# Stacked layer-0 tile for two chunks, a second DVE tile per chunk, smaller first loads: a compressed-interaction kernel

## The chip, the cores and the metric

The kernel runs on one core of a Trainium2 chip. The metric is the device time of one execution in microseconds (us). The engines are named as in the profile: PE is TensorE, DVE is VectorE, ACT is ScalarE, POOL is GpSimd, SP is the engine that issues the transfers.

## The reference

For x of 512 samples with 32 fields of 32 dimensions, three layers of a compressed interaction network:

```python
h = x
for i, (W, b) in enumerate(zip(Ws, bs)):          # W0 128 x 32*32, W1 128 x 64*32, W2 1 x 64*32
    z = relu(einsum('bhd,bmd,ohm->bod', h, x, W.reshape(O, H, F)) + b[None, :, None])
    if i < n_layers - 1:
        h, direct = z[:, :O // 2], z[:, O // 2:]  # 64 hidden rows and 64 direct rows
    else:
        direct = z
    directs.append(direct)
out = concatenate(directs, axis=1).sum(-1)        # 512 x 129
```

All is float32.

## The kernel before

The 512 x 32 columns (sample, dimension) are cut into 32 chunks of 512. For a chunk, the products h*x are formed in SBUF as tiles of 128 rows by 512 columns, and PE multiplies them by weight tiles of 128 x 128, adding up in one PSUM bank.

Layer 0 uses that h is x: products of fields m and m+s for shifts s of 0 to 16 are enough. Four shifts lie in a tile, so 16 shifts take four tiles (granule 0), and shift 16, which has only 16 different products, lies in a fifth tile, the stack: 32 rows in each of three copies, which hold the high part for w's high part, the high part for w's low part, and the low part. Layer 1 has 16 tiles, in granules 1 to 4 of four tiles. Granules 1 and 3 use the near tiles of x (`xn`, four tiles, beside `X4`, the plain fields, and the stack's fields), granules 2 and 4 the far ones (`xf`). Granules 1 and 2 multiply by `h1[0]`, granules 3 and 4 by `h1[1]`. In the loop over chunks, every engine does in chunk i granule 0 of layer 0 of chunk i + 1 first, and then granules 1 to 4 of layer 1 of chunk i.

A tile goes through PE in one of two ways. Either it is multiplied as f32, in two instructions. Or it is split: ACT copies it to `hi` in the rounded fp32r type (line 515), POOL takes `lo = prod - hi` (line 505), and PE does three fp32r matmuls, hi by w_hi, hi by w_lo, lo by w_hi (lines 257, 258, 270). `SPLIT = (3, 2, 3, 2, 3)` says how many of a granule's four tiles are split that way. In granule 3 one more tile is split with DVE in POOL's place: DVE multiplies three tiles into SBUF (line 372) and the fourth into a PSUM bank `prod_d` (line 378), ACT makes `hi_d` of it (line 520), and DVE makes `lo_d` (line 385, lines 262 to 266 on PE).

The order on each engine is that of the program, and semaphores join them. In chunk i of the steady part (numbers as in the granules):

- DVE: product 0; product for the stack (line 450, into `spare`); product 1; product 2; `stack_lo` (line 419); in odd chunks the reduction of `direct` (line 424); product 3 and `prod_d`; product 4; `lo_d`; in odd chunks `use_u` (lines 433 and 435). A product waits for a place in a ring of five, that is for PE to be done with the granule five before.
- ACT: two copies from layer 0 into `h1[0]` (line 535); `hi` 0; four copies into `h1[1]` (line 540); the stack's copy (line 524); layer 0's direct rows (line 546); `hi` 1; `hi` 2; the copy of the plain fields of chunk i + 2 to PSUM (line 569); `hi` 3 and `hi_d`; leaving layer 1 of the chunk before (lines 556 and 561); `hi` 4.
- POOL: `lo` of granules 0 to 4.
- PE: granules 0 to 4, in even chunks the matmuls of layer 2 behind granule 3 (line 305).

DVE's part, the core of it, with `make_lo_d` at its place:

```python
multiply(number(i, j), fields, h1[:, which, :], dve_split(i, j))
if dve_split(i, j):
    multiply_d(i, fields, h1[:, which, :])
if i and j == DVE_GRANULE + 1:
    make_lo_d(i)
if 0 < i < last and j == 2:
    make_stack_lo(i)
if i % 2 and j == 2:
    ...
    sum_direct(i // 2, slice(0, P) if i > 1 else slice(0, HALF))
```

In the opening, layer 0 of chunks 0 and 1 is done as f32 tile by tile from loads in parts, and w1's low parts are made by POOL in two halves (line 499).

Of the kernel before, what the change touches and what calls it, by code (L numbers as in the profile page):

```python
# [11 lines left out]
P = 128  # L12
FIELDS = 32
# [23 lines left out]
OPENING_SPLIT = ((0, 0, 2, 2, 2), (3, 2, 2, 2, 3))  # L37

CLOSING_SPLIT = (0, 3, 3, 3, 3)
# [4 lines left out]
DVE_GRANULE = 3  # L44
DVE_TILES = 1
# [4 lines left out]
def dve_split(i, j):  # L50
    return DVE_TILES if i and j == DVE_GRANULE else 0
# [7 lines left out]
def cin_kernel(nc, x_near, x_far, x_cols, w0_straight, w0_mirrored, b0, w1, b1, w2, b2, ident, pick_b, out):  # L59
# [18 lines left out]
    with ExitStack() as ctx:  # L78
# [33 lines left out]
        hi_d = sb("hi_d", [P, DVE_TILES, CHUNK], F32R)  # L112
        lo_d = sb("lo_d", [P, DVE_TILES, CHUNK], F32R)
        stack = sb("stack", [3 * FIELDS, CHUNK], F32R)
# [16 lines left out]
        prod_d = psum("prod_d", [P, DVE_TILES, CHUNK])  # L131

        w0_loaded = [sem(f"w0_loaded{part}") for part in range(2)]
# [18 lines left out]
        lo_d_ready = sem("lo_d_ready")  # L152
        stack_prod_ready = sem("stack_prod_ready")
# [27 lines left out]
        def _(sp):  # L181
# [40 lines left out]
            load_far(1)  # L222
            load_xt(0)
# [3 lines left out]
            for i in range(chunks):  # L227
                if i + XN_RING <= last:
                    sp.wait_ge(prod_ready, number(i, 3) + 1)
                    if i:  # L230
                        sp.wait_ge(prod_d_ready, i)
                    load_near(i + XN_RING)
                if i + XF_RING <= last:
                    sp.wait_ge(prod_ready, number(i, 4) + 1)
                    load_far(i + XF_RING)
                if i % 2 and 3 <= i and (i - 3) // 2 + 2 < pairs:
                    p = (i - 3) // 2
                    sp.wait_ge(v_ready, p + 1)
                    load_xt(p + 2)
# [5 lines left out]
        def _(pe):  # L245
            def contract(i, j, acc, w, w_hi, w_lo, closes):
# [12 lines left out]
                if parts_d:  # L259
                    pe.wait_ge(hi_d_ready, i)  # L260
                    for t in range(parts_d):
                        pe.matmul(acc[:, :], w_hi[whole + t], hi_d[:, t, :], start=False, stop=False)  # L262
                        pe.matmul(acc[:, :], w_lo[whole + t], hi_d[:, t, :], start=False, stop=False)  # L263
                    pe.wait_ge(lo_d_ready, i)
                    for t in range(parts_d):
                        pe.matmul(acc[:, :], w_hi[whole + t], lo_d[:, t, :], start=False, stop=False)  # L266
# [18 lines left out]
            def opening(i, acc):  # L285

                for t in range(GROUP):
                    if i == 0 and t < 2:
                        pe.wait_ge(w0_summed, t + 1)
# [5 lines left out]
                pe.wait_ge(stack_prod_ready, i + 1)  # L295
                pe.matmul(acc[:, :], w0a[0:FIELDS, GROUP, :], first_stack[:, :], start=False,  # L296
# [23 lines left out]
            for i in range(chunks):  # L320
# [3 lines left out]
                elif i < last:  # L324
# [42 lines left out]
        def _(dve):  # L367
# [7 lines left out]
            def multiply_d(i, fields, by):  # L375
                if i > 1:
                    dve.wait_ge(lo_d_ready, i - 1)
                dve.tensor_tensor(prod_d[:, :, :], fields[:, GROUP - DVE_TILES:, :],
                                  by.unsqueeze(1).broadcast_to([P, DVE_TILES, CHUNK]), ALU.mult).then_inc(prod_d_ready, 1)

            def make_lo_d(i):
                dve.wait_ge(hi_d_ready, i)
                if i > 1:
                    dve.wait_ge(granule_done, number(i - 1, DVE_GRANULE) + 1)
                dve.tensor_tensor(lo_d[:, :, :], prod_d[:, :, :], hi_d[:, :, :].bitcast(F32),  # L385
# [11 lines left out]
            def opening(i):  # L397

                for t in range(GROUP):
                    if t == 0:  # L400
                        dve.wait_ge(opening_loaded[2 * i], 16)
                    elif i == 0 and t < GROUP - 1:
# [5 lines left out]
                    if i == 0 and t == 0:  # L408
                        sum_w0(1, slice(1, T0))
                if i:  # L410

                    dve.wait_ge(granule_done, 1)
                dve.tensor_tensor(first_stack[:, :], xn[0:FIELDS, i, STACK, :], xn[0:FIELDS, i, X4, :],
                                  ALU.mult).then_inc(stack_prod_ready, 1)

            def make_stack_lo(i):
                dve.wait_ge(stack_hi_ready, i)
                rows = slice(2 * FIELDS, 3 * FIELDS)
# [71 lines left out]
        def _(pool):  # L490
            pool.wait_ge(w_hi_ready, 1)
            pool.tensor_tensor(w0_lo[:, :, :], w0a[:, 0:SPLIT[0], :], w0_hi[:, 0:SPLIT[0], :].bitcast(F32),
                               ALU.subtract).then_inc(w_lo_ready, 1)
            for i in range(chunks):
                for j in range(i == last, GRANULES):
                    if i == 0 and j in (2, 3):
                        some = slice((j - 2) * T1 // 2, (j - 1) * T1 // 2)
                        pool.wait_ge(w_hi_ready, j)
                        pool.tensor_tensor(w1_lo[:, some, :], w1s[:, some, :], w1_hi[:, some, :].bitcast(F32),  # L499
                                           ALU.subtract).then_inc(w_lo_ready, 1)  # L500
# [8 lines left out]
        def _(act):  # L509
            def make_hi(i, j):  # L510
# [153 lines left out]
```

## Time and profile before

| what | value |
| --- | --- |
| median of 3 executions | 525.31 us (525.24 to 526.82) |
| the profiled execution | 525.03 us |
| its span | 523.1 us |
| granted TensorE clock | 0.999 of full speed |
| PE busy | 508.2 us (97%) |
| POOL busy | 479.0 us (92%) |
| DVE busy | 459.2 us (88%) |
| ACT busy | 446.1 us (85%) |
| DMA | 88.40 MB, mean 169 GB/s |

The span is the time from the first to the last instruction in the profile. It is 1.9 us shorter than the execution's own time. Busy time is the time in which an engine has an instruction under way; consecutive instructions can overlap by some hundredths of a microsecond. A wait is put down to what released it.

### The profile page before, as it was taken

How to read it: one execution, taken by the hardware profiler on the slowest of the kernel's cores; microseconds unless marked ns; L12 is line 12 of the kernel's file. 1: busy time of each engine (PE TensorE's matmuls, PEld its weight loads, DVE VectorE, ACT ScalarE, POOL GpSimd, SP SyncE). 2: the span in 40 equal slices, each digit the busy share in tenths (PEclk: the TensorE clock that was granted, in tenths of full speed). 3: DMA queues.
4: the chain of work that ended last, by engine and by line, in shares of the span. 5: the costliest groups of instructions: out<-in, count | busy, mean ns of one | idle time of the engine just before them, and what ended most of it. 6: DMA issues, size and time to landing. Idle time of an engine off the chain costs nothing.

```text
span 523.1 us, 5439 instructions
## 1 busy us (share of the span) xinstructions
PE 508.2 (97%) x1890; PEld 346.3 (66%) x1890; DVE 459.2 (88%) x346; ACT 446.1 (85%) x542; POOL 479.0 (92%) x164
## 2 busy tenths in 40 slices
PE   3989999999999999999999999999999999999996
PEld 1356766767667676766767676677666767676674
DVE  4899898989989899998989999999898989999762
ACT  1789989898998989889898998989899898998951
POOL 0399999999999999999999999999999999999991
PEclk9999999999999999999999999999999999999999
DMA  7945555342555424455433455534355542442000
GB/s 268 415 198 202 202 212 200 138 165 111 208 202 210 184 96 158 177 211 202 171 154 107 192 202 211 200 112 159 143 211 202 203 165 91 178 187 91 0 1 20
DMA packets 13850, 88.40 MB, mean 169 GB/s; under 512 B 2176, under 2 KB 4608, under 8 KB 5760
## 3 DMA queue, kind: packets, MB, share of 16 engines
q1 hardware_dynamic: 13824, 88.06, 43.6%
q8 instruction: 15, 0.25, 0.2%
q14 instruction: 11, 0.09, 0.1%
HBM read 87.79 MB, written 0.26 MB: 168 GB/s over the span
## 4 chain that ended last, share of the span: by engine, by line
PE 95%; ACT 1%; DMA 1%; issue 1%; DVE 1%; POOL 0%; SPq 0%; DVEq 0%; ACTq 0%
PE acc L252 31%; PE acc L270 18%; PE acc L257 18%; PE acc L258 18%; PE u L305 3%; PE acc L266 1%; PE acc L263 1%; PE acc L262 1%; PE acc L333 1%; DMA xn<-in_x_near 1%; PE acc L294 1%; ACT h L540 0%; POOL w_lo L499 0%; DVE prod L406 0%; ACT h L535 0%
## 5 line engine op out<-in xcount | busy, mean ns | idle before, releaser
L505 POOL TENSOR_TENSOR lo<-prod,hi 128x1536 fp32r<-128x1536 f32 (+1 forms) x157 | 473.2, 3062 | 12.7 <-ACT hi L515 12.7
L515 ACT ACTIVATE hi<-prod 128x1536 fp32r<-128x1536 f32 (+1 forms) x157 | 202.7, 1309 | 38.1 <-DVE prod L372 35.9
L257 PE MATMUL acc<-hi,w_hi 128*128 128x512 f32 x407 | 222.9, 548 | 0.0
L372 DVE TENSOR_TENSOR prod<-xf,h 128x2048 f32<-128x2048 f32 x64 | 146.3, 2286 | 24.7 <-PE acc L270 22.4
L252 PE MATMUL acc<-prod,w1s 128*128 128x512 f32 x328 | 162.6, 595 | 2.2 <-issue 1.3
L258 PE MATMUL acc<-hi,w_lo 128*128 128x512 f32 x407 | 160.3, 394 | 0.0
L372 DVE TENSOR_TENSOR prod<-xn,h 128x2048 f32<-128x2048 f32 x64 | 129.7, 2026 | 7.1 <-PE acc L270 3.9
L270 PE MATMUL acc<-lo,w_hi 128*128 128x512 f32 x407 | 120.3, 395 | 0.0
L257 PEld LDWEIGHTS acc<-hi,w_hi 128*128 128x128 f32 x407 | 76.7, 189 | 48.3 <-issue 35.5
L258 PEld LDWEIGHTS acc<-hi,w_lo 128*128 128x128 f32 x407 | 76.7, 189 | 48.1 <-issue 37.4
L270 PEld LDWEIGHTS acc<-lo,w_hi 128*128 128x128 f32 x407 | 77.0, 189 | 18.5
L540 ACT ACTIVATE h<-acc,b0s 32x512 f32<-32x512 f32 x124 | 80.0, 645 | 3.1
L252 PEld LDWEIGHTS acc<-prod,w1s 128*128 128x128 f32 x328 | 60.4, 189 | 31.8 <-issue 20.3
L372 DVE TENSOR_TENSOR prod<-xn,fields 128x2048 f32<-128x2048 f32 x30 | 68.5, 2283 | 3.7 <-PE acc L333 3.6
L535 ACT ACTIVATE h<-acc,b0s 64x512 f32<-64x512 f32 x62 | 40.4, 651 | 8.8 <-PE acc L296 7.3
L252 PE MATMUL acc<-prod,w0a 128*128 128x512 f32 x60 | 30.6, 591 | 0.0
L556 ACT ACTIVATE h<-acc,b1s 64x512 f32<-64x512 f32 (+1 forms) x33 | 21.9, 666 | 7.9 <-PE acc L270 7.5
L385 DVE TENSOR_TENSOR lo_d<-prod_d,hi_d 128x512 fp32r<-128x512 f32 x31 | 21.2, 685 | 2.0 <-ACT hi_d L520 1.9
L561 ACT ACTIVATE direct<-acc,b1s 64x512 f32<-64x512 f32 x31 | 21.3, 686 | 0.9 <-DVE sums L424 0.2
L546 ACT ACTIVATE direct<-acc,b0s 64x512 f32<-64x512 f32 x31 | 21.3, 688 | 0.8
L424 DVE TENSOR_REDUCE sums<-direct 128x32 f32<-128x1024 f32 (+2 forms) x18 | 20.9, 1160 | 1.2 <-ACT direct L561 0.7
L419 DVE TENSOR_TENSOR stack<-spare,stack 32x512 fp32r<-32x512 f32 x30 | 20.6, 688 | 0.9
(51 smaller groups left out, 270.4 us busy)
## 6 DMA issues: line engine op xcount, KB each, us to landing
xn<-in_x_near SPq DMA_DIRECT2D x30, 1536.0 KB, 6.4
xf<-in_x_far SPq DMA_DIRECT2D x32, 1024.0 KB, 6.7
xn<-in_x_near SPq DMA_DIRECT2D x4, 512.0 KB, 5.8
xt<-in_x_cols SPq DMA_DIRECT2D x16, 128.0 KB, 6.1
xn<-in_x_near SPq DMA_DIRECT2D x1, 1024.0 KB, 9.5
w1s<-in_w SPq DMA_DIRECT2D x2, 512.0 KB, 10.7
out<-w0b_res SPq DMA_DIRECT2D x1, 258.0 KB, 2.8
w0a<-in_w_straight SPq DMA_DIRECT2D x1, 256.0 KB, 3.8
```

What stands on the lines that cost most here:

```text
L252: mm = pe.matmul(acc[:, :], w[t], prod[:, place, t, :], start=closes[0] and t == parts, stop=closes[1] and not parts and t == GROUP - 1)
L257: pe.matmul(acc[:, :], w_hi[t], hi[:, place, t, :], start=False, stop=False)
L258: pe.matmul(acc[:, :], w_lo[t], hi[:, place, t, :], start=False, stop=False)
L270: mm = pe.matmul(acc[:, :], w_hi[t], lo[:, place, t, :], start=False, stop=closes[1] and t == parts - 1)
L372: dve.tensor_tensor(prod[:, n % RING, 0:whole, :], fields[:, 0:whole, :], by.unsqueeze(1).broadcast_to([P, whole, CHUNK]), ALU.mult).then_ ...
L505: pool.tensor_tensor(lo[:, place, some, :], prod[:, place, some, :], hi[:, place, some, :].bitcast(F32), ALU.subtract).then_inc(lo_ready, 1)
L515: act.activation(hi[:, n % RING, some, :], prod[:, n % RING, some, :], ACT.Copy).then_inc(hi_ready, 1)
L535: act.activation(h1[half * HALF:(half + 1) * HALF, 0, :], acc[0:HALF, :], ACT.Relu, bias=b0s[0:HALF, :]).then_inc(h1_ready, 1)
L540: act.activation(h1[q * FIELDS:(q + 1) * FIELDS, 1, :], acc[of, :], ACT.Relu, bias=b0s[of, :]).then_inc(h1_ready, 1)
L546: act.activation(direct[0:HALF, i % 2 * CHUNK:(i % 2 + 1) * CHUNK], u[HALF:P, :] if i == 1 else acc0[HALF:P, :], ACT.Relu, bias=b0s[HALF:P ...
L556: act.activation(h2[i % 2 * HALF:(i % 2 + 1) * HALF, some], acc[0:HALF, some], ACT.Relu, bias=b1s[0:HALF, :]).then_inc(h2_ready, 1)
L561: act.activation(direct[HALF:P, i % 2 * CHUNK:(i % 2 + 1) * CHUNK], acc1[HALF:P, :], ACT.Relu, bias=b1s[HALF:P, :]).then_inc(direct1_ready, 1)
```

## The change

The stack's tile holds 16 rows of each of two chunks, so it is made once for a pair of chunks. Its fields come in a transfer of their own, `x_pair`, into `xp` (96 rows by two factors by 512), and no longer as a sixth tile of `xn`. One factor is copied to PSUM by ACT (`copy_pair`, in even chunks behind granule 3), DVE multiplies in place in `spare` (odd chunks), and then come the stack's copy and `stack_lo` as before, in odd chunks alone. W0 has two tiles for it, one for each chunk of the pair, with zeros for the other chunk's rows.

Granule 1 gets a DVE tile as well. `prod_d` stays one PSUM bank, which granule 1 and granule 3 use in turn; `hi_d` and `lo_d` have two places. The `lo_d` of granule 1 stands behind product 2.

In the opening, the first loads are smaller and in another order (w0 in three parts, b0 behind chunk 1's tiles), chunk 0 has one split tile in granule 1, and w1's low parts are made in quarters for which PE waits one by one. In the last chunk POOL's part of granule 1 goes from three tiles to two.

The core of the diff:

```diff
-OPENING_SPLIT = ((0, 0, 2, 2, 2), (3, 2, 2, 2, 3))
-CLOSING_SPLIT = (0, 3, 3, 3, 3)
+OPENING_SPLIT = ((0, 1, 2, 2, 2), (3, 2, 2, 2, 3))
+CLOSING_SPLIT = (0, 2, 3, 3, 3)
-DVE_GRANULE = 3
-DVE_TILES = 1
+DVE_GRANULES = (1, 3)
 def dve_split(i, j):
-    return DVE_TILES if i and j == DVE_GRANULE else 0
+    return int(i > 0 and j in DVE_GRANULES)
...
 load_near_part(0, 0, NEAR + 1, opening_loaded[0])
 load_w0(0, slice(0, 1))
-load_w0(1, slice(1, T0))
-load_near_part(0, NEAR + 1, NEAR + 3, opening_loaded[1])
-load_near_part(0, NEAR + 3, NEAR_TILES, xn_loaded[0])
-sp.dma_start(b0s[:, :], b0).then_inc(b0_loaded, 16)
+load_near_part(0, NEAR + 1, NEAR + 2, opening_loaded[1])
+load_w0(1, slice(1, 3))
+load_near_part(0, NEAR + 2, NEAR_TILES, xn_loaded[0])
+load_w0(2, slice(3, T0))
+load_pair(0, slice(0, FIELDS))
 load_near_part(1, 0, NEAR + 1, opening_loaded[2])
 load_near_part(1, NEAR + 1, NEAR_TILES, xn_loaded[1])
+sp.dma_start(b0s[:, :], b0).then_inc(b0_loaded, 16)
...
-            def multiply_d(i, fields, by):
+            def multiply_d(i, j, fields, by):
+                d = dve_number(i, j)
+                if d > 1:
+                    dve.wait_ge(lo_d_ready, d - 1)
+                dve.tensor_tensor(prod_d[:, :], fields[:, GROUP - 1, :], by, ALU.mult).then_inc(prod_d_ready, 1)
+
+            def make_lo_d(i, j):
+                dve.wait_ge(hi_d_ready, dve_number(i, j))
                 if i > 1:
+                    dve.wait_ge(granule_done, number(i - 1, j) + 1)
+                dve.tensor_tensor(lo_d[:, dve_place(j), :], prod_d[:, :], hi_d[:, dve_place(j), :].bitcast(F32),
                                   ALU.subtract).then_inc(lo_d_ready, 1)
...
                 if 0 < i < last:
                     layer0(number(i, 0), i + 1)
-                    rows = slice(0, 3 * FIELDS)
-                    dve.tensor_tensor(spare[rows, :], xn[rows, (i + 1) % XN_RING, STACK, :], fields4[rows, :],
+                if i % 2 and i < last:
+                    p = (i + 1) // 2
+                    dve.wait_ge(pair_ready, p)
+                    dve.wait_ge(xp_loaded, 16 * (p + 1))
+                    dve.tensor_tensor(spare[0:STACKED, :], spare[0:STACKED, :], xp[:, 1, :],
                                       ALU.mult).then_inc(stack_prod_ready, 1)
...
                     if dve_split(i, j):
-                        multiply_d(i, fields, h1[:, which, :])
-                    if i and j == DVE_GRANULE + 1:
-                        make_lo_d(i)
-                    if 0 < i < last and j == 2:
-                        make_stack_lo(i)
+                        multiply_d(i, j, fields, h1[:, which, :])
+                    if i % 2 and i < last and j == 2:
+                        make_stack_lo((i + 1) // 2)
+                    if i and j - 1 in DVE_GRANULES:
+                        make_lo_d(i, j - 1)
...
+            def copy_pair(p):
+                act.wait_ge(xp_loaded, 16 * (p + 1))
+                if p > 1:
+                    act.wait_ge(stack_lo_ready, p - 1)
+                act.activation(spare[0:STACKED, :], xp[:, 0, :], ACT.Copy).then_inc(pair_ready, 1)
...
+                    if i % 2 == 0 and i + 2 < last and j == (4 if i == 0 else 3):
+                        copy_pair(i // 2 + 1)
```

## Rows read from the trace of the kernel before

**Rows 1.** The page: busy us (share of the span) xinstructions of each engine.
```profile
PE 508.2 (97%) x1890; PEld 346.3 (66%) x1890; DVE 459.2 (88%) x346; ACT 446.1 (85%) x542; POOL 479.0 (92%) x164
```

**Rows 2.** Windows: busy time of each engine in one pair of chunks.
```profile
257.38:288.55 31.17, 31.17 (x119) 21.64 (x118) 28.58 (x23) 28.07 (x35) 30.23 (x11) 1.00 0.45 173
```

**Rows 3.** Waits: engine, line, waited for: us in total, times, longest us.
```profile
ACT hi L515 <- DVE prod L372: 35.9, 46, 1.3
...
DVE prod L372 <- PE acc L270: 26.3, 52, 1.2
...
DVE lo_d L385 <- ACT hi_d L520: 1.9, 2, 1.4
```

**Rows 4.** Timeline of PE, first rows of granules 1, 2, 3 and layer 2: start, length.
```profile
272.52 1.88 PE L252 MATMUL acc<-prod,w1s 128*128 128x512 f32 x4
...
275.64 1.02 PE L252 MATMUL acc<-prod,w1s 128*128 128x512 f32 x2
...
278.58 1.02 PE L252 MATMUL acc<-prod,w1s 128*128 128x512 f32 x2
...
281.54 1.00 PE L305 MATMUL u<-w2s,h 128*128 128x64 f32 x8
```

**Rows 5.** Timeline of the opening, all engines.
```profile
20.05 2.29 DVE L372 TENSOR_TENSOR prod<-xf,h 128x2048 f32<-128x2048 f32 x1 [0.47 <-DMA xf<-in_x_far]
...
26.04 2.39 POOL L499 TENSOR_TENSOR w_lo<-w1s,w_hi 128x1024 fp32r<-128x1024 f32 x1
...
28.53 1.96 PE L252 MATMUL acc<-prod,w1s 128*128 128x512 f32 x4 [1.34 <-issue]
...
29.11 1.47 ACT L515 ACTIVATE hi<-prod 128x1536 fp32r<-128x1536 f32 x1
```

**Rows 6.** Timeline of DVE in two odd chunks, the second being the last chunk.
```profile
250.75 1.22 DVE L424 TENSOR_REDUCE sums<-direct 128x32 f32<-128x1024 f32 x1
252.00 1.75 DVE L372 TENSOR_TENSOR prod<-xn,h 128x1536 f32<-128x1536 f32 x1
...
257.31 0.41 DVE L433 TENSOR_TENSOR v<-u,xt 128x256 f32<-128x256 f32 x1
...
258.09 2.28 DVE L372 TENSOR_TENSOR prod<-xn,fields 128x2048 f32<-128x2048 f32 x1
...
498.57 1.74 DVE L372 TENSOR_TENSOR prod<-xn,h 128x1536 f32<-128x1536 f32 x1
...
500.83 2.28 DVE L372 TENSOR_TENSOR prod<-xf,h 128x2048 f32<-128x2048 f32 x1
```

**Rows 7.** Timeline of ACT from granule 3 to the fields' copy a chunk later.
```profile
268.84 1.04 ACT L515 ACTIVATE hi<-prod 128x1024 fp32r<-128x1024 f32 x1
269.91 0.60 ACT L520 ACTIVATE hi_d<-prod_d 128x512 fp32r<-128x512 f32 x1
...
273.47 1.33 ACT L535 ACTIVATE h<-acc,b0s 64x512 f32<-64x512 f32 x2
275.14 1.49 ACT L515 ACTIVATE hi<-prod 128x1536 fp32r<-128x1536 f32 x1 [0.35 <-DVE prod L372]
...
279.25 0.58 ACT L524 ACTIVATE stack<-spare 96x512 fp32r<-96x512 f32 x1
...
280.57 2.44 ACT L515 ACTIVATE hi<-prod 128x1024 fp32r<-128x1024 f32 x2
283.03 0.60 ACT L569 ACTIVATE fields<-xn 128x512 f32<-128x512 f32 x1
```

**Rows 8.** Lines by form, POOL: xcount | busy us, mean ns | idle before.
```profile
L505 POOL TENSOR_TENSOR lo<-prod,hi 128x1536 fp32r<-128x1536 f32 x93 | 325.1, 3515 | 1.1 <-ACT hi L515 1.1
L505 POOL TENSOR_TENSOR lo<-prod,hi 128x1024 fp32r<-128x1024 f32 x64 | 153.7, 2404 | 11.5 <-ACT hi L515 11.5
```

**Rows 9.** Timeline of the end.
```profile
515.34 0.87 PE L270 MATMUL acc<-lo,w_hi 128*128 128x512 f32 x3
516.25 0.76 DVE L479 TENSOR_SCALAR direct<-acc,b1s 64x512 f32<-64x512 f32 x1 [10.35 <-PE acc L270]
```

More of the change, by code:

```diff
@@ L111, in cin_kernel @@
         lo = sb("lo", [P, RING, MOST, CHUNK], F32R)
-        hi_d = sb("hi_d", [P, DVE_TILES, CHUNK], F32R)
-        lo_d = sb("lo_d", [P, DVE_TILES, CHUNK], F32R)
-        stack = sb("stack", [3 * FIELDS, CHUNK], F32R)
+        hi_d = sb("hi_d", [P, len(DVE_GRANULES), CHUNK], F32R)
+        lo_d = sb("lo_d", [P, len(DVE_GRANULES), CHUNK], F32R)
+        xp = sb("xp", [STACKED, 2, CHUNK])
+        stack = sb("stack", [STACKED, CHUNK], F32R)
         h2 = sb("h2", [P, CHUNK])
@@ L130, in cin_kernel @@
         h1 = psum("h1", [P, 2, CHUNK])
-        prod_d = psum("prod_d", [P, DVE_TILES, CHUNK])
-        w0_loaded = [sem(f"w0_loaded{part}") for part in range(2)]
+        prod_d = psum("prod_d", [P, CHUNK])
+        w0_loaded = [sem(f"w0_loaded{part}") for part in range(3)]
         w1_loaded = [sem(f"w1_loaded{half}") for half in range(2)]
@@ L235, in _ @@
                     load_far(i + XF_RING)
+                if i % 2 and (i + 3) // 2 < pairs:
+                    sp.wait_ge(stack_prod_ready, (i + 3) // 2)
+                    load_pair((i + 3) // 2, slice(0, STACKED))
                 if i % 2 and 3 <= i and (i - 3) // 2 + 2 < pairs:
@@ L259, in contract @@
                 if parts_d:
[L260 to L266, printed above, removed]
+                    d, at = dve_number(i, j), dve_place(j)
+                    pe.wait_ge(hi_d_ready, d)
+                    pe.matmul(acc[:, :], w_hi[whole], hi_d[:, at, :], start=False, stop=False)
+                    pe.matmul(acc[:, :], w_lo[whole], hi_d[:, at, :], start=False, stop=False)
+                    pe.wait_ge(lo_d_ready, d)
+                    pe.matmul(acc[:, :], w_hi[whole], lo_d[:, at, :], start=False, stop=False)
                 if parts:
@@ L408, in opening, with make_stack_lo @@
                     if i == 0 and t == 0:
[L409 to L418, printed above, removed]
+                        sum_w0(1, slice(1, 3))
+                    if i == 0 and t == 2:
+                        sum_w0(2, slice(3, T0))
+            def make_stack_lo(p):
+                dve.wait_ge(stack_hi_ready, p)
+                rows = slice(2 * FIELDS, STACKED)
                 dve.tensor_tensor(stack[rows, :], spare[rows, :], stack[rows, :].bitcast(F32),
@@ L492, in _ @@
             pool.tensor_tensor(w0_lo[:, :, :], w0a[:, 0:SPLIT[0], :], w0_hi[:, 0:SPLIT[0], :].bitcast(F32),
-                               ALU.subtract).then_inc(w_lo_ready, 1)
+                               ALU.subtract).then_inc(w0_lo_ready, 1)
             for i in range(chunks):
                 for j in range(i == last, GRANULES):
[L496 to L500, printed above, removed]
+                    if i == 0 and j in (1, 3):
+                        pool.wait_ge(w_hi_ready, 2 + j // 2)
+                        for quarter in range(j - 1, j + 1):
+                            some = slice(quarter * GROUP, (quarter + 1) * GROUP)
+                            pool.tensor_tensor(w1_lo[:, some, :], w1s[:, some, :], w1_hi[:, some, :].bitcast(F32),
+                                               ALU.subtract).then_inc(w1_lo_ready, 1)
                     if not split(i, j):
@@ L620 @@
     rotated = [(lane + 4 * t + quadrant) % fields for t in range(ROT)]
-    near = np.stack([lane] + rotated[:GROUP] + [(lane + fields // 2) % fields], axis=1)
+    near = np.stack([lane] + rotated[:GROUP], axis=1)
     far = np.stack(rotated[GROUP:], axis=1)
@@ L624 @@
     x_far = np.ascontiguousarray(chunked[:, far]).reshape(-1, GROUP * CHUNK)
+    half = fields // 2
+    both = chunked.reshape(-1, 2, 2, half, CHUNK).transpose(0, 3, 2, 1, 4)
+    both = both.transpose(0, 3, 1, 2, 4).reshape(-1, fields, 2 * CHUNK)
+    x_pair = np.ascontiguousarray(np.tile(both, (1, 3, 1))).reshape(-1, 2 * CHUNK)
     w0 = np.asarray(L0_rec_W0).reshape(P, fields, fields)
@@ L628 @@
     mirrored = np.zeros((P, T0, P), w0.dtype)
-    for s in range(17):
-        m = np.arange(fields if s < 16 else fields // 2)
-        for copy in range(3 if s == 16 else 1):
-            rows = (s % 4 + copy) * fields + m
-            straight[rows, s // 4] = w0[:, m, (m + s) % fields].T
-            if s:
-                mirrored[rows, s // 4] = w0[:, (m + s) % fields, m].T
+    for s in range(16):
+        m = np.arange(fields)
+        rows = s % 4 * fields + m
+        straight[rows, s // 4] = w0[:, m, (m + s) % fields].T
+        if s:
+            mirrored[rows, s // 4] = w0[:, (m + s) % fields, m].T
+    m = np.arange(half)
+    for chunk in range(2):
+        for copy in range(3):
+            rows = copy * fields + chunk * half + m
+            straight[rows, GROUP + chunk] = w0[:, m, m + half].T
+            mirrored[rows, GROUP + chunk] = w0[:, m + half, m].T
     w1_all = np.asarray(L0_rec_W1).reshape(P, HALF, fields)
     w1 = np.zeros((P, T1, P), w1_all.dtype)
-    for j, (which, half) in enumerate(LAYER1):
+    for j, (which, far_tiles) in enumerate(LAYER1):
         for t in range(GROUP):
             h = lane + fields * ((quadrant + which) % 2)
-            w1[:, j * GROUP + t] = w1_all[:, h, rotated[half * GROUP + t]].T
+            w1[:, j * GROUP + t] = w1_all[:, h, rotated[far_tiles * GROUP + t]].T
     w2 = np.zeros((2, HALF, 2, fields), np.asarray(L0_rec_W2).dtype)
```

95 lines of the change are left out of this document (55 added, 40 removed).

## The prediction

> **What bounds the kernel now.** I read the page's busy times first [rows 1]: TensorE is busy 508.2 of 523.1 us, GpSimd (POOL) 479.0, VectorE (DVE) 459.2, ScalarE (ACT) 446.1. One engine is full, and three others have 8 to 15% left. Then the stretch of one pair of chunks [rows 2]: 31.17 us, all of them TensorE's. A pair takes 31.17 us as long as the others keep up, and POOL (30.23), DVE (28.58) and ACT (28.07) do. The list of waits [rows 3] shows how: DVE waits for TensorE (26.3 us: a place of the ring of five products has to come free), ACT waits for DVE (35.9 us), and TensorE waits for neither of them in the steady part. DVE's wait for `hi_d` is only 1.9 us in two places, so the dependency that goes the other way, from ACT back to DVE, costs nothing today. The reader should keep that row in mind, since the change adds a second dependency of that kind in each chunk.
>
> **The change on TensorE.** Per chunk one more tile goes the split way (three fast matmuls) and not the full f32 way. The granules can be laid off in [rows 4]: the granule with two f32 tiles lasts from 272.52 to 275.64, 3.12 us; the one that already has a DVE tile lasts from 278.58 to 281.54, 2.96 us. Granule 1 becomes like the latter, so 0.16 us less. That holds in chunks 1 to 30, and chunk 0 gets one split tile more; in the last chunk a POOL tile is only exchanged for a DVE tile. 31 x 0.163 = 5.1 us less on TensorE, or 30.84 us a pair.
>
> **The change in the opening.** The first loads are smaller and w1's low parts come in quarters. Before, TensorE starts granule 3 of chunk 0 at 28.53, after POOL's second half of w1's low part (26.04 to 28.43) [rows 5]. The quarter that it needs would end near 26.4, and then POOL's own low part of that granule, near 30.0, is what comes last; I get the granule's end 1.2 us earlier. Bounds: nothing, and the whole 2.1 us. The spare bytes (a tile less of chunks 0 to 2) bring the transfer for which DVE waits at 20.05 about 0.65 us forward.
>
> **The change's work on the other engines.** POOL: unchanged but for 1.1 us less in the last chunk. DVE, per chunk: the product is cut in two (1.75 + 0.69 against 2.29, +0.15), one more `lo_d` (0.69), and of the two stack instructions (0.69 each) only half are left (-0.69): +0.15 us. ACT, per chunk: one more `hi_d` (+0.60) [rows 7]; half a stack copy is saved and half a copy of the pair's fields is added, which cancel. The pair's copy (96 rows, SBUF to PSUM) isn't in the trace; the nearest rows are the stack's copy at 0.58 and the fields' at 0.60 [rows 7], and I take 0.56 start to start, with 0.5 and 0.6 as its bounds. The product in place in `spare` is taken at the 0.69 of the other 512-wide ones. So the sums of work are: TensorE 30.84 a pair, POOL 30.2, ACT 30.1 (without waits), DVE 28.9. By sums alone nothing passes TensorE. The order decides otherwise.
>
> **Where the new wait lies.** After the change DVE does in chunk i: product 0, [odd: stack product], product 1 in two parts, product 2, [odd: `stack_lo`], `lo_d` of granule 1, [odd: reduction of `direct`], product 3 in two parts, product 4, `lo_d` of granule 3, [odd: `use_u`]. The new `lo_d` needs ACT's new `hi_d`. ACT comes to that late: first it has the six copies out of layer 0, `hi` 0, direct, [odd: stack], `hi` 1. In the trace ACT starts `hi` 1 at 280.57 [rows 7], and with 1.07 for it and 0.60 for `hi_d` that one would end at 282.2. Behind the waiting `lo_d` stands product 3, and ACT needs that for `hi` 3. That closes a loop which has neither TensorE nor the ring in it, and no buffering can hide it. Call X the end of `hi_d` of granule 1, and go round.
>
> From an odd chunk to the even one:
> - DVE: 0.03 to start, `lo_d` 0.61 (its 0.69 less the 0.08 by which the next one overlaps, as 1.75 + 0.69 take 2.26 from 498.57 to 500.83), reduction to product 3 1.25, product 3 1.75 [rows 6], 0.03 across: `hi` 3 starts at X + 3.67. ACT's own work behind `hi_d`, which is `hi` 2 and the fields' copy, ends at X + 2.0. ACT stands still for 1.6 us.
> - ACT from `hi` 3 to `hi` 0: 268.84 to 273.47 is 4.63, and two copies 1.35 [rows 7], thus X + 9.65. But DVE's product 0 comes at 3.67 - 1.78 (product 3's start) + 2.26 (498.57 to 500.83) + 2.20 (product 4, 2.28 less 0.08) + 0.61 + 0.78 (257.31 to 258.09) + 2.28 [rows 6] = 10.03, and `hi` 0 starts at X + 10.06.
> - `hi` 0 to `hi` 1: 275.14 to 280.57 is 5.43 with the stack's copy, 4.82 without. Then 1.07 + 0.60. Round: **16.55 us**.
>
> From an even chunk to the odd one: no reduction, `hi` 3 at 0.03 + 0.61 + 1.75 + 0.03 = 2.42; 5.98 to `hi` 0 and 0.56 for the pair's copy; 5.43 with the stack's copy, 1.67. Round: **16.06 us**.
>
> Does DVE come first? Behind an odd X it has 0.64 + 1.25 + 2.26 + 2.20 + 0.61 + 0.78 + 2.20 + 2.26 + 2.28 = 14.5 us of work until the next `lo_d` of that kind; behind an even one product 1 waits for the copies out of layer 0 at X + 9.07, and 2.26 + 2.28 + 0.69 make it 14.3. So it waits, some 2 us each time. A pair takes 32.61 us, against 31.17 before: +1.44. The POOL chain behind (30.2 a pair) and TensorE (30.84) follow with room.
>
> **The sum over the run.** `hi` 0 of chunk 1 stays near 29.1 [rows 5]: the products are 0.65 us earlier, the new pair's copy ahead of it takes 0.56. From there ACT is busy without a break: 1.5 + 2.6 + 0.6 + 0.7 + 1.4 (leaving layer 1) + 1.07 + 0.60: X of chunk 1 at 37.6. Chunk 2: 53.4 (product 0 comes last, no `use_u`). Chunk 3: 69.1 (layer 1 is left earlier, 15.7). To chunk 31 there are 14 pairs of 32.61 less the 2.1 of `hi` 0 and the stack's copy, which the last chunk lacks: 69.1 + 456.5 - 2.1 = 523.5. Behind that X POOL is the chain: `hi` 1 ended 0.6 before it, one low part of 2.4 and three of 3.5 [rows 8], so the last low part is there at X + 12.3; 0.9 for its matmuls (515.34 to 516.25), and 6.85 from DVE's start at 516.25 to the end of the span [rows 9]. Span 543.6 us. The profiled execution before took 525.03 with a span of 523.1, 1.9 more; the median is 525.31. That gives **545.5 us**, 3.8% slower.
>
> A rule of the Trainium skill is weighed in this paragraph alone. In the pair's stretch POOL is busy 30.23 of 31.17 us, while DVE does over 9 us a chunk of products with both inputs in SBUF. SBUF — State Buffer, section "Who interferes with whom", says that such an instruction and a POOL instruction that reads SBUF shut each other out for their whole length. [...]
>
> **Rivals.**
> 1. TensorE stays the bound: 525.0 - 5.1 - 1.2 = 518.7. For it: no sum of work passes 30.84. It holds if ACT's `hi_d` is ready within some 0.2 us of DVE's coming, or the round is under 15.4 us; the rows give 16.06 and 16.55, and I find no row to take a microsecond away. 0.11.
> 2. The loop binds by less than half: a pair of 31.2 to 32.0, if product 0 isn't waited for and ACT and DVE overlap more than the spacing of the rows: 524 to 536, about 531. The small end of that is no change. 0.10.
> 3. The loop and something more: POOL, which has 0.47 us a chunk left, is shut out as above, or the late stack or TensorE's idle gaps come into the chain: 0.5 us a pair or more on top, over 551, about 555. 0.05.
> 4. The change in the opening alone counts, the rest evens out: 523 to 525. It needs a pair of 31.17 by accident. 0.02.
>
> **How the numbers follow.** The forecast has 0.72. Its own range: without ACT's wait for product 0 (-0.4) and without the crossings (-0.1) a pair is 32.1, and the time 538; with 0.25 more a pair for instructions that can't overlap, 549. Rivals 1 and 4 lie below that, but 0.07 of rival 2 lies above 528, and 0.02 of rival 3 below 552: the range is 528 to 552, with 0.81. A measurement of this kernel tells 0.3% (1.6 us) from no change. Faster: rival 1 and the low ends of 2 and 4, 0.13. Same: 0.03. Slower: 0.84.
>
> **What would show it.** In the changed profile: waits of DVE's `lo_d` for ACT's `hi_d` go from 1.9 to some 50 us or more, over about 30 times; ACT's waits for the products stay large (about 2.4 us a pair) though ACT has more work; TensorE gets waits for POOL or ACT of 1.7 us a pair, and its share falls to about 93%; pairs are 32.6 us apart; granule 1 takes TensorE 2.95 us where it doesn't wait; the first waits of TensorE end about as before. It is wrong if TensorE is still busy without a gap and a pair takes 30.8 (rival 1), or if POOL's 3.5 us grow (rival 3).

## The result, and the profile after

The changed kernel takes 546.48 us in the median of 4 executions (544.34 to 548.47), the kernel before 525.27 us on the same chip: a ratio of 1.0399, 95% interval 1.0351 to 1.0446. The change makes the kernel 4% slower. The profiled execution took 548.47 us, with a span of 546.7.

First the page's busy times and granted clock, then the busy times in one pair of chunks (windows: the second number is TensorE's (PE) busy time, then PE's weight loads, VectorE (DVE), ScalarE (ACT), GpSimd (POOL), clock, DMA share, GB/s).

```profile
PE 515.8 (94%) x1921; PEld 352.2 (64%) x1921; DVE 455.5 (83%) x378; ACT 460.6 (84%) x574; POOL 481.6 (88%) x167
...
PEclk9999898899999999999999999999999999999998
```

```profile
266.87:299.12 32.25, 31.32 (x123) 21.87 (x121) 28.26 (x23) 28.98 (x37) 30.37 (x11) 1.00 0.45 163
299.12:331.37 32.25, 31.31 (x123) 21.85 (x121) 28.26 (x23) 28.98 (x37) 30.39 (x11) 1.00 0.44 163
```

Against [rows 1, 2]: a pair takes 32.25 us where it took 31.17, and none of the four engines is busy for all of it. DVE even has less to do than before. That is the picture of a loop of waits: every engine has idle time, and none of them alone sets the pace.

The waits, largest first, with the line, what was waited for, us in total, times, longest:

```profile
ACT hi L546 <- DVE prod L397: 46.1, 49, 2.2
...
POOL lo L536 <- ACT hi L546: 36.4, 51, 2.9
DVE lo_d L411 <- ACT hi_d L551: 35.2, 30, 3.1
...
DVE prod L397 <- PE acc L296: 13.4, 16, 3.2
...
PE acc L279 <- ACT h L597: 12.2, 12, 3.5
```

DVE's `lo_d` waited 1.9 us in two places before [rows 3], and 35.2 us in 30 now. TensorE's ring, for which DVE waited 26.3 us, is down to 13.4. Nearly new is the last row: TensorE waits for ACT's instruction at line 597, which leaves layer 1 of the chunk before (it empties that chunk's PSUM bank). In the kernel before, where that instruction is at line 556, it did so once:

```profile
PE acc L252 <- ACT h L556: 0.8, 1, 0.8
```

DVE's timeline of one pair, from the waiting `lo_d` of an odd chunk to those of the next two (start, length, instruction, idle before and who ended it):

```profile
266.90 0.69 DVE L411 TENSOR_TENSOR lo_d<-prod_d,hi_d 128x512 fp32r<-128x512 f32 x1 [0.54 <-ACT hi_d L551]
267.50 1.21 DVE L447 TENSOR_REDUCE sums<-direct 128x32 f32<-128x1024 f32 x1
268.63 1.75 DVE L397 TENSOR_TENSOR prod<-xn,h 128x1536 f32<-128x1536 f32 x1
...
274.47 2.28 DVE L397 TENSOR_TENSOR prod<-xn,fields 128x2048 f32<-128x2048 f32 x1
...
279.60 2.29 DVE L397 TENSOR_TENSOR prod<-xf,h 128x2048 f32<-128x2048 f32 x1 [0.58 <-ACT h L581]
283.40 0.69 DVE L411 TENSOR_TENSOR lo_d<-prod_d,hi_d 128x512 fp32r<-128x512 f32 x1 [1.52 <-ACT hi_d L551]
284.01 1.74 DVE L397 TENSOR_TENSOR prod<-xn,h 128x1536 f32<-128x1536 f32 x1
...
299.15 0.69 DVE L411 TENSOR_TENSOR lo_d<-prod_d,hi_d 128x512 fp32r<-128x512 f32 x1 [0.54 <-ACT hi_d L551]
```

And ACT's of the same time:

```profile
270.41 1.06 ACT L546 ACTIVATE hi<-prod 128x1024 fp32r<-128x1024 f32 x1 [1.54 <-DVE prod L397]
...
276.78 1.49 ACT L546 ACTIVATE hi<-prod 128x1536 fp32r<-128x1536 f32 x1 [0.69 <-DVE prod L397]
...
282.77 0.60 ACT L551 ACTIVATE hi_d<-prod_d 128x512 fp32r<-128x512 f32 x1
...
285.79 1.06 ACT L546 ACTIVATE hi<-prod 128x1024 fp32r<-128x1024 f32 x1 [0.41 <-DVE prod L397]
286.75 0.58 ACT L551 ACTIVATE hi_d<-prod_d 128x512 fp32r<-128x512 f32 x1
287.23 0.59 ACT L558 ACTIVATE spare<-xp 96x512 f32<-96x512 f32 x1
287.84 0.68 ACT L597 ACTIVATE h<-acc,b1s 64x512 f32<-64x512 f32 x1
...
290.76 1.33 ACT L576 ACTIVATE h<-acc,b0s 64x512 f32<-64x512 f32 x2
292.02 1.47 ACT L546 ACTIVATE hi<-prod 128x1536 fp32r<-128x1536 f32 x1
...
298.52 0.60 ACT L551 ACTIVATE hi_d<-prod_d 128x512 fp32r<-128x512 f32 x1
```

Read the two together, each row's end against the other's start. `lo_d` at 266.90, reduction, product 3 from 268.63 to 270.38, and ACT's `hi` 3 starts at 270.41 after 1.54 us of idleness. Product 0 ends at 276.75 and ACT's `hi` 0 starts at 276.78, after 0.69 idle. `hi_d` ends at 283.37 and `lo_d` starts at 283.40. So it goes round, with 0.03 us at each crossing: 16.50 us from odd to even, 15.75 from even to odd. From 285.79 to 299.12 ACT has no idle time, and that stretch is most of the second leg.

TensorE at the end of layer 0 and the start of granule 1 of the same chunk:

```profile
288.14 0.40 PE L359 MATMUL acc<-stack,w_hi 96*128 96x512 f32 x1
289.33 1.10 PE L279 MATMUL acc<-prod,w1s 128*128 128x512 f32 x2 [0.79 <-ACT h L597]
```

It stands for 0.79 us once in each pair (the window's idle time is 0.93; the other 0.14 are at the same place a chunk earlier). It adds up granules 1 to 4 in `acc1`, and ACT empties that bank of the chunk before only behind `hi` 3 and `hi_d` 3.

### The profile page after: what moved, and what is told of

Read it like the earlier page. It is cut to its first block, busy times and chain, and to the rows that moved or that the text cites. A ratio compares the mean times of both kernels' runs of the same rounds, so it can differ in the third digit from the quotient of the medians.

```text
span 546.7 us, 5692 instructions
## 1 busy us (share of the span) xinstructions
PE 515.8 (94%) x1921; PEld 352.2 (64%) x1921; DVE 455.5 (83%) x378; ACT 460.6 (84%) x574; POOL 481.6 (88%) x167
## 4 chain that ended last, share of the span: by engine, by line
PE 71%; ACT 8%; issue 8%; DVE 7%; DMA 4%; SPq 1%; DVEq 0%; ACTq 0%
PE acc L279 20%; PE acc L285 14%; PE acc L284 14%; PE acc L296 13%; DVE prod L397 5%; DMA xp<-in_x_pair 3%; ACT h L581 2%; PE acc L290 2%; PE acc L292 2%; PE acc L289 2%; PE u L331 2%; ACT hi L546 2%; ACT hi_d L551 1%; DMA w0b_res<-in_w_mirrored 1%; PE acc L359 1%
## 5 line engine op out<-in xcount | busy, mean ns | idle before, releaser
L536 POOL TENSOR_TENSOR lo<-prod,hi 128x1536 fp32r<-128x1536 f32 (+2 forms) x158 | 475.3, 3035 | 36.6 <-ACT hi L546 36.4
L546 ACT ACTIVATE hi<-prod 128x1536 fp32r<-128x1536 f32 (+2 forms) x158 | 205.9, 1303 | 47.7 <-DVE prod L397 46.1
L279 PE MATMUL acc<-prod,w1s 128*128 128x512 f32 x266 | 138.8, 607 | 16.0 <-ACT h L597 12.2
L397 DVE TENSOR_TENSOR prod<-xn,h 128x1536 f32<-128x1536 f32 (+1 forms) x64 | 112.9, 1764 | 15.0 <-PE acc L296 11.6
L411 DVE TENSOR_TENSOR lo_d<-prod_d,hi_d 128x512 fp32r<-128x512 f32 x62 | 42.6, 687 | 35.2 <-ACT hi_d L551 35.2
L279 PEld LDWEIGHTS acc<-prod,w1s 128*128 128x128 f32 x266 | 47.0, 190 | 38.0 <-ACT h L597 19.8
L405 DVE TENSOR_TENSOR prod_d<-xn,h 128x512 f32<-128x512 f32 x62 | 42.7, 688 | 0.0
L551 ACT ACTIVATE hi_d<-prod_d 128x512 fp32r<-128x512 f32 x62 | 36.6, 590 | 0.8
L290 PE MATMUL acc<-hi_d,w_lo 128*128 128x512 f32 x62 | 25.1, 404 | 0.0
L292 PE MATMUL acc<-lo_d,w_hi 128*128 128x512 f32 x62 | 24.8, 401 | 0.0
```

The costliest lines, as they stand in the source:

```text
L279: mm = pe.matmul(acc[:, :], w[t], prod[:, place, t, :], start=closes[0] and t == parts, stop=closes[1] and not parts and t == GROUP - 1)
L397: dve.tensor_tensor(prod[:, n % RING, 0:whole, :], fields[:, 0:whole, :], by.unsqueeze(1).broadcast_to([P, whole, CHUNK]), ALU.mult).then_ ...
L405: dve.tensor_tensor(prod_d[:, :], fields[:, GROUP - 1, :], by, ALU.mult).then_inc(prod_d_ready, 1)
L411: dve.tensor_tensor(lo_d[:, dve_place(j), :], prod_d[:, :], hi_d[:, dve_place(j), :].bitcast(F32), ALU.subtract).then_inc(lo_d_ready, 1)
L536: pool.tensor_tensor(lo[:, place, some, :], prod[:, place, some, :], hi[:, place, some, :].bitcast(F32), ALU.subtract).then_inc(lo_ready, 1)
L546: act.activation(hi[:, n % RING, some, :], prod[:, n % RING, some, :], ACT.Copy).then_inc(hi_ready, 1)
```

## The experiments

Three theories about the loss of 21 us stood against each other. **Loop**: DVE's new `lo_d` waits for ACT's `hi_d`, product 3 is queued behind it, and ACT waits for product 3. **Work**: ACT has one copy a chunk more and no room for it, in whatever order. **Leaving**: TensorE waits for ACT to leave layer 1, as the profile's row of line 597 says. All medians are of 4 or more executions, and all ratios are to the kernel before on the same chip.

**e1: `lo_d` of granule 1 moved out of product 3's way.**

```diff
 multiply(number(i, j), fields, h1[:, which, :], dve_split(i, j))
+if i and j == 3:
+    make_lo_d(i, 1)
 if dve_split(i, j):
     multiply_d(i, j, fields, h1[:, which, :])
...
-if i and j - 1 in DVE_GRANULES:
-    make_lo_d(i, j - 1)
+if i and j == 4:
+    make_lo_d(i, 3)
```

> The changed kernel with DVE's lo_d of granule 1 moved from behind product 2 to behind the three-tile part of product 3. No instruction is added or taken away. Loop theory (DVE's lo_d waits for ACT's hi_d, product 3 is queued behind it, ACT waits for product 3): the loop is cut, TensorE sets the pace again, a pair of chunks takes 30.8 to 31.0 us and not 32.25, the time is 519 to 524 us. Work theory (ACT has one more copy a chunk and no room, the order is no matter): stays at 544 to 548. Leaving theory (TensorE waits for ACT to leave layer 1, which the second hi_d delays): stays within 2 us of 546, since ACT's order is unchanged.

Measured: 531.82 us, ratio 1.0118 (1.0093 to 1.0142). 14.7 us of the 21.2 us of loss come back by moving an instruction to another place on its engine. The work theory is out: the work is the same. So is leaving as the only cause, since ACT's order is unchanged. But the loop theory's number is missed too, by some 8 us. A pair takes 31.50 us, and not the 30.85 that TensorE needs:

```profile
258.53:290.03 31.50, 31.07 (x122) 21.94 (x121) 28.63 (x24) 29.01 (x36) 30.38 (x11) 1.00 0.47 167
```

What was left is shown by its timelines of ACT and TensorE, the first row being ACT's last instruction of leaving layer 1:

```profile
277.05 0.68 ACT L605 ACTIVATE direct<-acc,b1s 64x512 f32<-64x512 f32 x1
```

```profile
277.01 0.39 PE L359 MATMUL acc<-stack,w_hi 96*128 96x512 f32 x1
277.83 1.10 PE L279 MATMUL acc<-prod,w1s 128*128 128x512 f32 x2 [0.43 <-issue]
```

ACT is done at 277.73 and TensorE starts granule 1 at 277.83. By its own work it could have started at 277.24, since such matmuls follow each other after 0.23 us. Read with the waits of this run (DVE's products for TensorE, 23.0 us, ACT's copies for DVE's products, 26.7 us), this points to a second loop behind the first: TensorE, its ring, DVE, ACT up to the leaving of layer 1, TensorE. e7 below tests it.

**e2: no second DVE tile.** `DVE_GRANULES = (3,)` and the last chunk's split as before; the shared stack, the loads and chunk 0's split tile stay.

```diff
-CLOSING_SPLIT = (0, 2, 3, 3, 3)
+CLOSING_SPLIT = (0, 3, 3, 3, 3)
-DVE_GRANULES = (1, 3)
+DVE_GRANULES = (3,)
```

> The changed kernel without the second DVE tile: granule 1 is as before, the shared stacked tile, the smaller loads and chunk 0's split tile stay. Loop theory: no new wait of DVE, TensorE at 31.17 us a pair, opening up to 1.2 us shorter, so 523 to 526. If the shared stack (pair copy, product in place in PSUM, its own transfer) were what costs: over 530.

Measured: 524.72 us, ratio 0.9979 (0.9966 to 0.9992). The whole loss hangs on the second tile. The other parts of the change together gain about 0.2%, 1.1 us by the ratio (its interval: 0.4 to 1.8 us), which can hardly be told from nothing.

**e3: the disputed wait made longer.** ACT makes `hi_d` of granule 1 behind `hi` 2, with the same instructions.

```diff
 act.activation(hi[:, n % RING, some, :], prod[:, n % RING, some, :], ACT.Copy).then_inc(hi_ready, 1)
-if dve_split(i, j):
-    ...
+if j != 1:
+    make_hi_d(i, j)
+if j == 2:
+    make_hi_d(i, 1)
```

> The changed kernel with ACT's hi_d of granule 1 moved behind hi 2: same instructions, DVE's lo_d gets what it waits for 1.5 us later. Loop theory: both legs of the loop grow by 1.5 us less what ACT no longer has to wait for product 3, which is nothing since it stands still there anyway: 3.0 us a pair, 45 us over the run, 585 to 595. Work theory: 546, the work is the same. Leaving theory: 546 to 550, since ACT leaves layer 1 as late as before.

Measured: 592.71 us, ratio 1.1296 (1.1272 to 1.132), as the loop theory had it and 43 us above the highest value that the others expected. Two pairs of its windows:

```profile
287.31:322.31 35.00, 31.31 (x122) 21.85 (x121) 28.27 (x23) 28.97 (x36) 30.36 (x11) 1.00 0.42 151
322.31:358.41 36.10, 32.42 (x120) 22.61 (x119) 28.27 (x23) 29.07 (x36) 31.34 (x12) 0.95 0.40 146
```

The first is 2.75 us longer than in the changed kernel, where 3.0 was expected; the second has 1.1 us on top, in which the granted clock was lower (0.95).

**e4: layer 1 is left earlier**, ahead of `hi` 3.

```diff
-LEAVE1_AFTER = RING - 2
+LEAVE1_AFTER = RING - 3
```

> The changed kernel with ACT leaving layer 1 of the chunk before (two instructions, 1.4 us) ahead of hi 3 and not behind hi_d 3. Leaving theory: TensorE gets its accumulator 1.7 us or more earlier, its 32 us of waits for that go, 515 to 525. Loop theory: the two instructions partly fill ACT's standstill before hi 3. From odd to even product 0 still comes last, nothing changes; from even to odd hi 3 starts at X + 3.4 in place of X + 2.4 but 1.4 fewer follow, so 0.4 us less a pair: 538 to 543.

Measured: 535.64 us, ratio 1.0191 (1.0174 to 1.0209), between the two theories: far above what leaving as the only cause would give, and 2.4 us below the loop theory's range. DVE's `lo_d` starts behind its wait at 261.65, 278.16 and 293.40: the leg from odd to even is 16.51 us, untouched as expected, the other 15.24, which is 0.5 shorter. A pair takes 31.75. The two traced executions are 11.7 us apart in their spans. The shorter legs are 6.6 us of that. 2.0 are a stretch in which the changed kernel's TensorE ran at a lower clock (below), and this one's did not. Another 2.8 are at the end, behind the `hi_d` of granule 1 of chunk 31: 24.2 us in the changed kernel, 21.5 here. That last part the expectation didn't have; it is the same wait of TensorE's, taken up in the next section.

**e5: the reduction ahead of `lo_d`.** In odd chunks DVE does something useful in the time of its wait.

```diff
-if i and j - 1 in DVE_GRANULES:
-    make_lo_d(i, j - 1)
 if i % 2 and j == 2:
     ...
     sum_direct(i // 2, slice(0, P) if i > 1 else slice(0, HALF))
+if i and j - 1 in DVE_GRANULES:
+    make_lo_d(i, j - 1)
```

> The changed kernel with DVE's reduction of direct (odd chunks) ahead of the lo_d of granule 1 and not behind it. Loop theory: DVE does the reduction in part in the time in which it waited (0.54 us in odd chunks), so product 3 comes about 0.4 us earlier in odd chunks and the leg from odd to even shortens by as much: 31.85 us a pair for 32.25, 538 to 543 us. Work theory and leaving theory: 545 to 548, the same work and the same place of leaving layer 1.

Measured: 538.9 us, ratio 1.0258 (1.0225 to 1.029); in the loop theory's range and below the others'. A pair takes 31.86 us, where 31.85 was expected:

```profile
262.65:294.51 31.86, 31.08 (x122) 21.86 (x120) 28.36 (x23) 28.97 (x37) 30.28 (x11) 1.00 0.47 165
```

**e6: the second tile in the kernel before**, with the stack made in every chunk and the old loads. The edits are those of the change for `dve_split`, `prod_d`, `multiply_d`, `make_lo_d` and `hi_d`, on the old kernel, and nothing for the stack. One more was needed: ACT's wait for the first reduction before it leaves layer 1 of chunk 0 is dropped, as the change does.

> The kernel before with the second DVE tile alone, lo_d behind product 2 as in the change: the stack is made in every chunk, the loads are those of before, chunk 0 as before. Loop theory: the stack's copy (0.6 us) comes into the leg from odd to even and the pair's copy (0.6 us) leaves the other, product 0 is unchanged: 32.3 us a pair, no wait of ACT for the pair's transfer at the start: 543 to 548. If the shared stack were a part of the loss: clearly under 540. If it saved something that the loop needs, as its less work on DVE was meant to: over 552.

Measured: 547.31 us, ratio 1.0412 (1.0386 to 1.0438), and 32.29 us for a pair:

```profile
265.21:297.50 32.29, 31.32 (x122) 21.85 (x122) 29.53 (x25) 29.01 (x37) 30.41 (x11) 1.00 0.43 167
```

DVE has 1.27 us more to do in a pair than in the changed kernel, and the time is the same. The shared stack takes work from DVE, but DVE's work wasn't what counted.

**e7: both moves**, e1 and e4 together.

> The changed kernel with lo_d of granule 1 behind the three-tile part of product 3, and ACT leaving layer 1 ahead of hi 3. With the first move alone a pair took 31.50 us, and TensorE waited 0.6 us in each pair for ACT to leave layer 1; that is the second loop. Loop theory with two loops: both are cut, TensorE's own 30.85 us a pair remain, 518.5 to 523 us, faster than before. If what was left were ACT's or POOL's work: 530 to 532 as with the first move alone.

Measured: 520.9 us, ratio 0.9915 (0.9889 to 0.9941), as the theory of two loops had it. This version beats both kernels, the one before by 0.85%. TensorE is busy for the whole of a pair:

```profile
251.23:282.08 30.85, 30.85 (x122) 22.03 (x121) 28.52 (x25) 28.91 (x37) 30.29 (x11) 1.00 0.47 171
```

DVE's `lo_d` still waits for ACT here (24.5 us, 28 times). In this pair, and nearly everywhere in the steady part, it is the `lo_d` of granule 3, behind product 4, that waits, with the next chunk's work behind it:

```profile
270.46 0.69 DVE L411 TENSOR_TENSOR lo_d<-prod_d,hi_d 128x512 fp32r<-128x512 f32 x1 [1.19 <-ACT hi_d L553]
271.07 2.28 DVE L397 TENSOR_TENSOR prod<-xn,fields 128x2048 f32<-128x2048 f32 x1
```

It costs nothing, as TensorE has no gap in the pair. A wait's length says little; what is queued behind it, and whether that is late for the engine that sets the pace, says more. e4 shows the same: its `lo_d` waits are longer than the changed kernel's (57.0 us against 35.2), and it is faster.

**e8: e7 with the first pair's transfer issued ahead of chunk 1's far tiles.**

```diff
-load_far(1)
 sp.wait_ge(stack_prod_ready, 1)
 load_pair(1, slice(0, STACKED))
+load_far(1)
```

> As e7, and the first pair's transfer of 96 rows is issued ahead of the far tiles of chunk 1: ACT waited for it until 29.95 us, 2.3 us. If that wait at the start comes through to the end: 1.5 to 2.3 us less than e7. If TensorE, which has other waits there, covers it: the same as e7 within 0.5 us.

Measured: 520.56 us, ratio 0.9908 (0.9877 to 0.9939). No difference from e7 can be told, but this doesn't test what it was meant to. In e7's own trace ACT waited only 0.30 us for the pair's transfer and copied at 27.11; the 2.3 us and the 29.95 of the expectation are the changed kernel's. In e8 the wait is gone, and the copy ran at 28.16. The wait differs between traces with the same order of transfers (0.4 us in e3, 1.0 in e1 and e2, 2.2 and 2.3 in e5 and e4). Whether a late start comes through to the end stays open.

**e9: a control, the kernel before with e4's move.**

> The kernel before with ACT leaving layer 1 ahead of hi 3, a control for the second move. There TensorE is busy without a gap and waits for no one, so the move has nothing to give: 525 us, within 0.2%. If the move were worth something by itself: 523 or less, and a part of the gain of the kernel with both moves would be due to it and not to the tile.

Measured: 524.05 us, ratio 0.9982 (0.997 to 0.9994). About 1 us (by the interval 0.3 to 1.6) of e7's gain of 4.7 us is the move's own.

## Why the prediction was right, and which of its steps missed

The time (545.5 against 546.48), the sign and the loop were as forecast. Several terms were off, and they partly cancelled: that the time came within 1 us is luck in part. The span of the traced execution is 3.1 us above the forecast's 543.6: start +2.7, of which 0.5 was made up by chunk 3, pairs -5.0, a stretch at the lower clock +2.0, the last pair -0.3, the end +4.4, and -0.2 behind it. X is, as in the prediction, the end of `hi_d` of granule 1.

- **TensorE's own work**: forecast 30.84 us a pair. The changed kernel never shows it, but e7 does: 30.85. TensorE was to wait 1.7 us a pair; it loses 1.40 (32.25 less 30.85), 0.93 of it shown as idle. Its share is 94%, forecast 93%.
- **The loop, odd to even**: forecast 16.55, measured 16.50, with the wait for product 0 as the last to come (0.69 idle before `hi` 0). Two of its terms are off and cancel: `hi` 0 starts at X + 9.91 and not 10.06, and `hi` 0 to `hi` 1 takes 4.91 and not 4.82. **Even to odd**: 16.06, measured 15.75. The 0.31 are all between `hi` 3 and `hi` 0: 285.79 to 292.02 is 6.23, where 5.98 + 0.56 was put in. `hi` 3 and `hi_d` take 0.96 and 0.48 start to start, where the kernel before had 1.07 [rows 7] and 0.62 (`hi_d` at 269.91, the next instruction at 270.53); the two copies out of layer 0 take 1.26 and not 1.35; the pair's copy takes 0.61 and not 0.56. Over 14 pairs that is 4.3 us too much, and with the small rest of the other leg 5.0 (14 x 0.36).
- **The start**: X of chunk 1 was forecast at 37.6 and came at 40.33. The step that failed is "the new pair's copy ahead of it takes 0.56". Its length was nearly right (0.60), but its transfer wasn't there. It was issued at 13.01, and ACT waited 2.34 us for it. The forecast put this wait at nothing: of the queue it weighs only the far tiles' transfer.

```profile
29.95 0.60 ACT L558 ACTIVATE spare<-xp 96x512 f32<-96x512 f32 x1 [2.34 <-DMA xp<-in_x_pair]
```

- **A stretch at the lower clock**: X of chunk 5 came at 103.57, 15.73 behind X of chunk 4, as in the other legs of that kind (15.75). But DVE wasn't there. Its product 1 had waited 3.23 us for TensorE, which then ran at the lower clock (last section), and `lo_d` started 2.07 after X. X of chunk 6 is 18.54 behind in place of 16.50: 2.0 us that the forecast didn't have.

```profile
99.65 1.76 DVE L397 TENSOR_TENSOR prod<-xn,h 128x1536 f32<-128x1536 f32 x1 [3.23 <-PE acc L296]
...
105.64 0.69 DVE L411 TENSOR_TENSOR lo_d<-prod_d,hi_d 128x512 fp32r<-128x512 f32 x1
```

```profile
102.97 0.60 ACT L551 ACTIVATE hi_d<-prod_d 128x512 fp32r<-128x512 f32 x1
```

- **X of chunk 31**: forecast 523.5, measured 522.46, the sum of the terms so far and the shorter last pair.
- **The end**: here the step "TensorE (30.84) follow with room" failed. The forecast put the end of TensorE's work 0.9 us behind POOL's last low part, at X + 13.2. POOL's chain was right: it ended at 534.68, X + 12.2. But DVE's instruction that waits for TensorE started at 540.03, 4.4 us after the forecast's place. TensorE had no room. It may start granule 1 of chunk 30 only when ACT has left layer 1 of chunk 29, which in this loop comes behind `hi` 3. ACT was done at 514.50, TensorE started at 514.60, and from there it has 25.4 us of work to the end without a gap: the four granules of chunk 30 and the four of chunk 31. (Chunk 31's go to layer 0's bank, and its granule 1 doesn't wait for ACT to leave layer 1 of chunk 30.)

```profile
513.82 0.68 ACT L603 ACTIVATE direct<-acc,b1s 64x512 f32<-64x512 f32 x1
```

```profile
514.60 1.10 PE L279 MATMUL acc<-prod,w1s 128*128 128x512 f32 x2 [0.31 <-issue]
```

```profile
514.60:540.03 25.43, 25.39 (x101) 18.04 (x101) 13.16 (x14) 14.12 (x18) 18.43 (x6) 1.00 0.00 1
```

```profile
540.03 0.76 DVE L509 TENSOR_SCALAR direct<-acc,b1s 64x512 f32<-64x512 f32 x1 [9.16 <-PE acc L296]
```

The forecast names waits of TensorE's for ACT (1.7 us a pair), but doesn't carry them into the end: that TensorE's bank must be empty first is in no term of the sum. e4 confirms it: with layer 1 left earlier, TensorE starts granule 1 of chunk 30 2.4 us earlier relative to X of chunk 31, and DVE's instruction comes 2.4 us earlier too (X + 15.2 against X + 17.6). e1 shows what the same wait costs in the pairs when the first loop is cut (0.65 us a pair).
- **DVE's wait for `hi_d`**: forecast about 2 us each time, 50 us or more; measured 1.52 and 0.54 in turn, 35.2 in all. DVE came later than its own work would have brought it, since product 2 still waited (0.58 us, put down to line 581; TensorE had ended the granule five before just then, at 279.5, so it was likely the place in the ring). The same missed step: TensorE was late enough for the ring to bind. A wait that ends a loop can be shorter than forecast and the loop as long.
- **ACT's waits for products**: forecast 2.4 us a pair; 1.54 + 0.69 + 0.41 = 2.64.
- **The sums of work**: forecast DVE 28.9 and ACT 30.1 a pair, busy 28.26 and 28.98. DVE's sum took the cut of the product at 0.15 us from the whole lengths; start to start the two parts take 2.26 (268.63 to 270.89) where the whole one takes 2.20. ACT's 30.1 doesn't follow from 28.07 and two `hi_d` (29.3); it is near the length of the legs without waits, which measures 29.6. Nothing hung on either.
- **Rival 1** (TensorE stays the bound, 518.7) is near what the change gives in another order: e7's 520.9. **Rival 2** (a pair of 31.2 to 32.0) held no better than the forecast: 32.25 lies between its range and 32.61. **Rival 3** (POOL shut out): POOL's three-tile instruction took 3.508 us in the mean where it took 3.515 [rows 8], so it didn't grow. The prediction is wrong where it says that DVE does over 9 us a chunk of products with both inputs in SBUF: in both kernels `h1`, `fields4`, `spare` and `prod_d` are PSUM tensors, and a product of the steady part has one input in SBUF at most. The Trainium skill's SBUF — State Buffer, "Who interferes with whom", has the lock-out for VectorE instructions with two inputs in SBUF. So POOL's unchanged time neither supports nor contradicts it, and this part of rival 3 had no ground here.
- **The opening**: TensorE's granule 4 of chunk 0 starts at 31.12 where it started at 31.72, so granule 3 ended 0.6 us earlier and not 1.2. POOL's low part of that granule was the last to come, as forecast, but it ended near 30.5 and not 30.0, since POOL's quarters of w1 started only at 25.65. e2, which has the opening without the loop, gained 1.1 us by its ratio, with an interval that holds both numbers. DVE's product that waited for its transfer until 20.05 started 0.2 us earlier, not 0.65; it now waited for ACT.

Not settled is how much of the 2.0 us at the lower clock comes in every execution. The four lie 4 us apart. The traced one is the longest, with a mean granted clock of 0.987; the others had 0.995 to 0.996, so they spent less time at the lower clock; none of them was traced.

## What to carry to other kernels

Sums of work per engine say that a plan can't be faster than the largest; they don't say that it is as fast. When an instruction is added that makes engine A wait for engine B, where B already waits for A, walk round the loop with the durations of the trace, and ask what is queued behind the waiting instruction: 14.7 us hung on whether one product stood behind `lo_d` or ahead of it. Follow every semaphore in both directions, for the data and for the buffer that comes free, and look for the next loop before you believe that the first one was the only one; cutting both was worth 25.6 us here. Carry each wait through to the end of the run too: there the second loop cost 4.4 us that the sum over the pairs didn't show.

## What the runs showed of the hardware

TensorE's granted clock fell during a standstill, and stayed low after work had come back. In the changed kernel TensorE waited from 90.31 to 93.79 for ACT, and then worked without a gap:

```profile
93.79 2.04 PE L279 MATMUL acc<-prod,w1s 128*128 128x512 f32 x2 [3.48 <-ACT h L597]
```

The three windows are the standstill, the work right behind it, and what followed:

```profile
90.31:93.79 3.48, 0.00 (x0) 0.03 (x1) 3.48 (x4) 3.41 (x6) 3.48 (x2) 0.80 0.58 177
93.79:98.62 4.83, 4.83 (x10) 3.12 (x10) 2.63 (x2) 4.75 (x5) 4.83 (x2) 0.50 0.89 355
98.62:103.00 4.38, 4.38 (x17) 3.04 (x15) 2.76 (x3) 4.23 (x8) 3.70 (x2) 0.93 0.02 7
```

0.50 is the lower of the two levels, 1.2 GHz. The same part of granule 1 took 2.56 us at full clock (289.33 to 291.89) and 4.83 here. So a wait of TensorE's can cost more than its own length. The same first instruction of granule 1 is as slow (2.04 and 2.05 us in place of 1.10) behind a standstill of 2.72 us in e5 and one of 2.18 in e1; the clock from there on was 0.60 (91.35 to 95.00) and 0.56 (87.23 to 91.00). Standstills of 0.79 us, of which there is one in each pair, had no such effect (clock 1.00 in the pairs' windows).

For the standstills in between, the length alone didn't decide it. Ahead of layer 0 of chunk 3 TensorE stood for 1.71 us both in the changed kernel, where the clock then was 0.50 from 55 to 58 us, and in e4, where it stayed at 1.00. In e3 both of the pairs shown have standstills of 1.5 and 2.2 us; the first ran at 1.00, the second at 0.95 and took 1.1 us more.
